# A one-layer token tower with routed experts: zeroing moved off the transfer queues, the expert tasks written out, TensorE kept busy before them

## The diff under test

`y_blocks` is zeroed by four memsets of VectorE instead of one transfer of SyncE. SyncE starts on its rear zeros at the first of the five tables instead of the last; the split of 40 and 24 between SyncE and ScalarE stays. The 128 tasks are written out on TensorE, ScalarE and VectorE with constant waits, and registers are read for 32 tasks at a time; SyncE keeps its loop. TensorE makes 26 products of 512 columns that nobody reads, after the biases and once GpSimd has four dispatch transfers left to issue. The output product of attention is made three batches behind instead of four, after the scores of the newer sequence, and what hangs on it moves a batch earlier.

```diff
@@ -62,15 +62,17 @@
     ROUTED = (4, 4, 4, 4)
     RC = len(ROUTED)
     FROM = [sum(ROUTED[:c]) for c in range(RC + 1)]
-    LATEST = B + 8
-    MOMENTS_AT = (7, 11, 15, 19)
-    OUT_AFTER = 4
+    LATEST = B + 7
+    MOMENTS_AT = (6, 10, 14, 18)
+    OUT_AFTER = 3
     PICKS = 4
     REGION = 2 * N
     ROWLEN = D + 4
     NB = N * PICKS // P
     NT = NE + NB
     RING = 16
+    TURN = 32
+    WARM, SPINS = 5, 26
     W_BUFS = 4
     PR = 8
     BY_SP = 5
@@ -387,15 +389,14 @@
                 ge(sp, "rows_kept", (it - 1) * RING + r + 1)
                 sp.dma_start(x_t[:, r, :], x_rows[bass.ds(row, P), :]).then_inc(s(f"tile_loaded{r}"), 16)
 
-            sp.wait_ge(s("table_ready"), TABLES)
-            sp.dma_start(y_blocks[:], pad_rows[:, 0:D].unsqueeze(1).broadcast_to([P, NB + 1, D])
-                         ).then_inc(s("blocks_zero"), 16)
+            sp.wait_ge(s("table_ready"), 1)
             for k in range(BY_SP):
                 sp.load(pad_regs, pad_at[0:1, k * PR:(k + 1) * PR])
                 for r in range(PR):
                     row = sp.snap(pad_regs[r], min_val=0, max_val=NE * REGION - P)
                     sp.dma_start(x_rows[bass.ds(row, P), :], pad_rows[:]).then_inc(
                         s("padded_first" if k < 2 else "padded_rest"), 16)
+            sp.wait_ge(s("table_ready"), TABLES)
             sp.load(row_regs, tab_r[0:1, 0:RING])
             sp.wait_ge(s("padded_first"), 16 * (5 + 2 * PR))
             for k in range(2):
@@ -516,6 +517,8 @@
                         nc.gpsimd.indirect_dma_start(
                             x_rows, bass.IndirectOffsetOnAxis(ap=pick_row[:, c % 2, q, j:j + 1], axis=0),
                             payload[:, c % 2, q, j, :], None).then_inc(s(f"dispatched{c % 2}"), 16)
+                        if c == RC - 1 and (ROUTED[c] - q) * PICKS - j == WARM:
+                            nc.gpsimd.memset(rows_done[:, 0:1], 0.0).then_inc(s("nearly_sent"), 1)
 
 
             scaled_in(1)
@@ -778,11 +781,11 @@
                 ins.then_inc(s("rank_ps"), 1)
 
             def batch(n):
-                if 0 <= n - OUT_AFTER < B:
-                    out_proj(n - OUT_AFTER)
                 if n < B:
                     scores_for_max(n, 0)
                     scores_for_max(n, 1)
+                if 0 <= n - OUT_AFTER < B:
+                    out_proj(n - OUT_AFTER)
                 if 0 <= n - 2 < B:
                     context_back(n - 2)
                 for c in due(n, LOGITS):
@@ PE, tasks @@
-            def tile_in(it, r):
-                pe.wait_ge(s(f"tile_loaded{r}"), it * 16 + 16)
-                nc.tensor.transpose(x_bank[r % 2][:, 0:128], x_t[:, r, 0:D], ident[:]).then_inc(s("xT_t_ps"), 1)
-
-            def tile_up(it, r):
-                pe.wait_ge(s("xT_t"), it * RING + r + 1)
-                pe.wait_ge(s("w1_now"), it * RING + r + 1)
-                w1 = w_now[:, r % W_BUFS, 0:FF].rearrange("d (p c) -> d c p", c=FC)
+            def task_in(t):
+                pe.wait_ge(s(f"tile_loaded{t % RING}"), 16 * (t // RING + 1))
+                nc.tensor.transpose(x_bank[t % 2][:, 0:128], x_t[:, t % RING, 0:D], ident[:]).then_inc(s("xT_t_ps"), 1)
+
+            def task_up(t):
+                pe.wait_ge(s("xT_t"), t + 1)
+                pe.wait_ge(s("w1_now"), t + 1)
+                w1 = w_now[:, t % W_BUFS, 0:FF].rearrange("d (p c) -> d c p", c=FC)
                 for k in range(FC):
-                    nc.tensor.matmul(h_bank[k][r % 2][:, 0:128], w1[:, k, :], xT_t[:, r % 2, :], start=True,
+                    nc.tensor.matmul(h_bank[k][t % 2][:, 0:128], w1[:, k, :], xT_t[:, t % 2, :], start=True,
...
-            def tiles(it, last):
-                lo = slice(it * RING, it * RING + RING) if isinstance(it, int) else bass.ds(it * RING, RING)
-                pe.load(regs, tab_e[0:1, lo])
-                for r in range(RING):
-                    if isinstance(it, int) and not last and r == 0:
-                        tile_down(it, 0)
-                        tile_in(it, 2)
-                        tile_up(it, 1)
-                        continue
-                    ahead(tile_in, it, r + 2, last)
-                    ahead(tile_up, it, r + 1, last)
-                    tile_down(it, r)
-
+            regs = [pe.alloc_register(f"expert_p{r}") for r in range(TURN)]
             pe.wait_ge(s("table_ready"), TABLES)
             pe.wait_ge(s("experts_in"), 16 * 2 * -(-(NE - LATE) // E))
             pe.wait_ge(s("bias_added"), NCH)
-            tile_in(0, 0)
-            tile_up(0, 0)
-            tile_in(0, 1)
-            tiles(0, False)
-            pe.wait_ge(s("experts_late"), 16 * LATES)
-            with pe.Fori(1, NT // RING - 1) as it:
-                tiles(it, False)
-            tiles(NT // RING - 1, True)
-
+            pe.load(regs, tab_e[0:1, 0:TURN])
+            pe.wait_ge(s("nearly_sent"), 1)
+            for i in range(SPINS):
+                nc.tensor.matmul(scores[:, 2, :], ones[:], ones[:].unsqueeze(1).broadcast_to([P, 4, P]), start=True,
+                                 stop=True)
+            task_in(0)
+            task_up(0)
+            task_in(1)
+            task_down(0)
+            task_in(2)
+            task_up(1)
+            for t in range(1, NT):
+                if t % TURN == 0:
+                    pe.load(regs, tab_e[0:1, t:t + TURN])
+                if t == RING:
+                    pe.wait_ge(s("experts_late"), 16 * LATES)
+                if t + 2 < NT:
+                    task_in(t + 2)
+                if t + 1 < NT:
+                    task_up(t + 1)
+                task_down(t)
@@ -1111,12 +1105,12 @@
                 nc.scalar.copy(combT[:], scores[0:NE, 0, :]).then_inc(s("combT"), 1)
 
             act.wait_ge(s("table_ready"), 1)
-            regs = [act.alloc_register(f"expert{r}") for r in range(RING)]
+            regs = [act.alloc_register(f"expert{r}") for r in range(TURN)]
             for c in range(NCH):
                 combT_copy(c)
-                k = BY_SP + c
-                if k * PR < NE:
-                    act.load(regs[0:PR], pad_at[0:1, k * PR:(k + 1) * PR])
+                if c < NCH - 1:
+                    lo = BY_SP * PR + c * PR
+                    act.load(regs[0:PR], pad_at[0:1, lo:lo + PR])
                     for r in range(PR):
                         row = act.snap(regs[r], min_val=0, max_val=NE * REGION - P)
                         act.dma_start(x_rows[bass.ds(row, P), :], pad_rows[:]).then_inc(s("padded_rest"), 16)
@@ -1130,48 +1124,34 @@
             act.wait_ge(s("dispatched1"), 16 * PICKS * sum(ROUTED[1::2]))
             nc.scalar.copy(experts[:, NE - LATE:NE, FF:FF + FC], b1_late[:]).then_inc(s("b1_late_here"), 1)
 
...
+            AHEAD = W_BUFS - 1
+
+            def w1_copy(t):
+                e = act.snap(regs[t % TURN], min_val=0, max_val=NE - 1)
+
+                ge(act, "hT0", t - W_BUFS + 1)
+                ge(act, "hT1", t - W_BUFS + 1)
+                nc.scalar.copy(w_now[:, t % W_BUFS, :], experts[:, bass.ds(e, 1), 0:FF + FC].squeeze(1)
                                ).then_inc(s("w1_now"), 1)
...
+            act.load(regs, tab_e[0:1, 0:TURN])
+            for t in range(AHEAD):
+                w1_copy(t)
+            for t in range(NT):
+                relu(t)
+                if t + AHEAD == RING:
+                    act.wait_ge(s("experts_late"), 16 * LATES)
+                    act.wait_ge(s("b1_late_here"), 1)
+                if t + AHEAD < NT:
+                    if (t + AHEAD) % TURN == 0:
+                        act.load(regs, tab_e[0:1, t + AHEAD:t + AHEAD + TURN])
+                    w1_copy(t + AHEAD)
@@ -1464,10 +1444,11 @@
                               ).then_inc(s("payload_ready"), 1)
 
             def batch(n):
+                if n < B:
+                    maxima(n, 0)
                 if 0 <= n - OUT_AFTER < B:
                     residual(n - OUT_AFTER)
                 if n < B:
-                    maxima(n, 0)
                     maxima(n, 1)
                 if 0 <= n - 2 < B:
                     normed_context(n - 2)
@@ -1575,61 +1556,51 @@
             for c in range(RC):
                 combine_weights(c)
             for c in range(NCH):
+                lo = c * (NB // NCH)
+                V.memset(y_blocks[:, lo:lo + NB // NCH + (c == NCH - 1), :], 0.0).then_inc(s("blocks_zero"), 1)
                 biases(c)
 
...
+            def summed_up(t):
+                b = dve.snap(regs[t % TURN], min_val=0, max_val=NB)
+                dve.wait_ge(s(f"tile_loaded{t % RING}"), 16 * (t // RING + 1))
+
+                ge(dve, "rows_kept", t)
+                V.tensor_tensor(block_rows[:, bass.ds(b, 1)], block_rows[:, bass.ds(b, 1)], x_t[:, t % RING, D:D + 1],
+                                ALU.add).then_inc(s("rows_kept"), 1)
+                dve.wait_ge(s("y_ps"), t + 1)
+
+                ge(dve, "y_summed", t)
```

(93 more changed lines are left out.)

## The program it belongs to

```python
def _L0_tok_ref(input_ids, token_table, pos_table, row_table, col_table, w_spatial, ln_gamma, ln_beta):
    ...
    x = tok_emb + pos_emb + spatial * mask
    x = (x - mu) * jax.lax.rsqrt(var + LN_EPS) * ln_gamma + ln_beta
    return x

def _L0_attn_ref(x, W_q, W_k, W_v, W_o, ln_gamma, ln_beta):
    ...                                   # 8 heads of 16, T = 128
    scores = jnp.einsum('bhtd,bhsd->bhts', Q, K) / scale
    attn = jax.nn.softmax(scores, axis=-1)
    ctx = jnp.einsum('bhts,bhsd->bhtd', attn, V)
    ctx = ctx.transpose(0, 2, 1, 3).reshape(B, T, D)
    y = jnp.einsum('btd,ed->bte', ctx, W_o) + x
    return (y - mu) * jax.lax.rsqrt(var + EPS) * ln_gamma + ln_beta

def _L0_ffn_ref(x, g1, g2, W1, b1, W2, b2):       # 8 groups of 8 experts, the best 2 of each
    xt = x.reshape(-1, d)
    logits1 = xt @ g1
    v1, i1 = jax.lax.top_k(logits1, TOP_K_L1)
    ...
    logits2 = jnp.einsum('td,gde->tge', xt, g2)
    v2, i2 = jax.lax.top_k(logits2, TOP_K_L2)
    ...                                   # c1, c2: softmax of the picked logits, zero elsewhere
    h = jax.nn.relu(jnp.einsum('td,gedh->tgeh', xt, W1) + b1)
    y = jnp.einsum('tgeh,gehd->tged', h, W2) + b2
    group_out = jnp.einsum('tged,tge->tgd', y, c2)
    return jnp.einsum('tgd,tg->td', group_out, c1).reshape(B, S, d)

# x: (16, 128) token ids; every table float32, D = 128
h = _L0_tok_ref(x, ...)
h = h + _L0_attn_ref(_layernorm(h, axis=-1), ...)
h = h + _L0_ffn_ref(_layernorm(h, axis=-1), ...)
return h
```

## The kernel as it stood

| what | before |
|---|---|
| median of three runs | 385.9 us (385.64 to 388.02) |
| profiled execution | 386.14 us, span 384.2 us, mean granted TensorE clock 0.822 |
| busy share of the span | PE 70%, DVE 66%, POOL 46%, ACT 44% |
| first table of counts copied, all tables copied (DVE) | 153.68 us, 161.31 us |
| last dispatch transfer issued (POOL L516) | 181.46 us |
| 190 to 210 us | PE busy 2.83 of 20 us, granted clock 0.50, DMA share 0.98 |
| 210 to 234 us | PE busy 20.97 of 24 us, granted clock 0.79 |
| 234 to 256 us | PE busy 20.31 of 22 us, granted clock 1.00 |
| last task product to the end (PE L863, chain) | 360.49 us to 384.2 us |

### Profiler output for the unedited kernel

One profiled execution on the slowest core, in us unless ns is written; L12 is line 12 of the kernel. 1 busy time (PEld: TensorE's weight loads), 2 busy tenths in 40 slices (PEclk: granted clock), 3 DMA queues, 4 the chain that ended last, 5 costly groups with the idle time before them and its releaser, 6 DMA issues.

```text
span 384.2 us, 10475 instructions
## 1 busy us (share of the span) xinstructions
PE 269.6 (70%) x2472; PEld 226.1 (59%) x2473; DVE 254.7 (66%) x1008; ACT 169.0 (44%) x493; POOL 177.7 (46%) x322
## 2 busy tenths in 40 slices
PE   4978979999897332143320899989898999999600
PEld 1746656666665221022210798989898988989500
DVE  5765354799898968760000387878787878778546
ACT  1453654677485442000010265655565656556200
POOL 7024500203775777777000055535775756587400
PEclk9695999999898655555555599999999999999955
DMA  2799999800111111199997654333342433331096
GB/s 56 192 347 353 350 343 253 164 2 3 44 52 37 56 50 56 60 267 281 205 191 165 163 150 116 94 78 86 88 106 73 106 81 94 87 98 42 30 331 215
DMA packets 72683, 53.44 MB, mean 139 GB/s; under 512 B 7433, under 2 KB 68552, under 8 KB 72648
## 3 DMA queue, kind: packets, MB, share of 16 engines
q1 hardware_dynamic: 61722, 40.71, 40.6%
q0 software_dynamic: 4096, 8.53, 6.8%
q10 hardware_dynamic: 6830, 3.79, 4.6%
HBM read 30.46 MB, written 18.29 MB: 127 GB/s over the span
## 4 chain that ended last, share of the span: by engine, by line
PE 54%; DVE 20%; SPq 11%; issue 7%; DMA 3%; ACT 3%; POOL 1%; DVEq 0%; POOLq 0%; ACTq 0%
SPq L397 9%; PE scores L853 9%; PE routed L863 8%; PE context L863 7%; PE scores L846 4%; PE turned L853 4%; PE projected L853 4%; DVE h L1642 3%; PE scores L667 2%; DVE stage_area L1303 2%; PE scores L684 2%; DMA experts<-expert_outputs 1%; PE context L701 1%; SPq L394 1%; PE scores L687 1%
## 5 line engine op out<-in xcount | busy, mean ns | idle before, releaser
L1147 ACT ACTIVATE stage_area<-scores,stage_area 128x128 f32<-128x128 f32 x128 | 47.0, 367 | 71.4 <-PE scores L853 64.2
L516 POOL DMA_INDIRECT dispatched_rows<-experts,pick_row x64 | 63.5, 992 | 26.1 <-issue 18.6
L546 POOL DMA_INDIRECT expert_outputs<-stage_area,block_rows_i x64 | 64.0, 1001 | 18.6 <-POOL block_rows_i L544 17.5
L1140 ACT COPY stage_area<-experts 128x258 f32 x128 | 50.8, 399 | 8.6 <-DVE stage_area L1586 7.2
L853 PE MATMUL scores<-stage_area 128*128 128x128 f32 x256 | 54.0, 293 | 0.5 <-DVE stage_area L1582 0.5
L1582 DVE COPY stage_area<-scores 128x128 f32<-128x128 f32 x128 | 35.9, 281 | 25.3 <-PE scores L846 25.3
L846 PE MATMUL scores<-ident,stage_area 128*128 128x128 f32 x128 | 36.0, 281 | 22.0 <-DMA stage_area<-dispatched_rows 16.1
L541 POOL TENSOR_TENSOR rows_done<-block_rows,no_row 128x1 f32<-128x1 f32 x64 | 12.2, 191 | 70.1 <-DVE stage_area L1599 68.1
L853 PEld LDWEIGHTS scores<-stage_area 128*128 128x128 f32 x256 | 41.1, 201 | 2.8 <-DVE stage_area L1582 1.8
L863 PE MATMUL routed<-experts,stage_area 128*128 x256 | 40.3, 280 | 0.8
L863 PE MATMUL context<-experts,stage_area 128*128 x256 | 39.6, 277 | 0.0
(11 more groups left out here) (265 smaller groups left out, 570.6 us busy)
## 6 DMA issues: line engine op xcount, KB each, us to landing
experts<-in_L_ffn_W_dram SPq DMA_DIRECT2D x12, 1024.0 KB, 11.9
stage_area<-dispatched_rows SPq DMA_DIRECT2D x128, 66.0 KB
dispatched_rows<-pad_rows SPq DMA_DIRECT2D x4, 1056.0 KB, 14.3
stage_area<-pad_rows SPq DMA_DIRECT2D x1, 4160.0 KB, 23.4
experts<-expert_outputs SPq DMA_DIRECT2D x4, 1024.0 KB, 9.0
dispatched_rows<-pad_rows SPq DMA_DIRECT2D x41, 66.0 KB, 5.4
experts<-in_L_ffn_W_dram SPq DMA_DIRECT2D x2, 896.0 KB, 11.5
dispatched_rows<-pad_rows ACTq DMA_DIRECT2D x24, 66.0 KB
```

The costliest lines, as they stand in the source:

```text
L516: nc.gpsimd.indirect_dma_start(x_rows, bass.IndirectOffsetOnAxis(ap=pick_row[:, c % 2, q, j:j + 1], axis=0), payload[:, c % 2, q, j, :], N ...
L546: nc.gpsimd.indirect_dma_start(y_rows, bass.IndirectOffsetOnAxis(ap=block_rows_i[:, b:b + 1], axis=0), y_blocks[:, b, :], None).then_inc(s ...
L1140: nc.scalar.copy(w_now[:, r % W_BUFS, :], experts[:, bass.ds(e, 1), 0:FF + FC].squeeze(1)).then_inc(s("w1_now"), 1)
L1147: nc.scalar.activation(hT_t[:, r % 2, 0, :], h_bank[0][r % 2][:, 0:128], ACT.Relu, bias=w_now[:, r % W_BUFS, FF:FF + 1]).then_inc(s("hT0"), 1)
```

## A guess before measuring

The prediction saw the first task ending a long wait on transfers, then tasks at TensorE's pace. It summed 385.9 - 21 (earlier first task) - 4.5 (clock) - 8 (loop turns) to about 352 us, range 342 to 364.

## Timing with the edit

Faster: a run takes 3.6% less time than it did.

The changed kernel takes 372.8 us (median of four runs, 371.35 to 373.51) against 386.1 us (385.64 to 388.02). The ratio is 0.9641 with a 95% interval from 0.9596 to 0.9686: 3.6% faster, where 352 us had been forecast, in a range of 342 to 364. The profiled execution took 372.32 us, its span fell from 384.2 to 370.3 us, and the mean granted clock rose from 0.822 to 0.852.

What follows compares the result with a forecast made beforehand.

Steps and rivals of the forecast that it cites:

- three register loads stay, at perhaps 1.5 each: 8 us gained: At the task loop's turns: 1.8 us lost at each of seven boundaries, replaced by three register loads; 8 us gained.
- The first task: 5 us too early: Start of the 128 tasks: first task forecast near 191 instead of 212.41, 21 us gained.
- ScalarE's rear zeros and the bias steps end at 183: Before the first task: three groups of rear zeros and the bias step end near 183 instead of at 197.
- 8 us of spinning: Between bias steps and first task: 26 unread TensorE products take an estimated 8 us, the clock starting at its low level.
- ScalarE's first group was to start near 162: ScalarE before the first task: its rear zeros, done between the bias steps, start near 162.
- SyncE's zeros, to be out by 175: SyncE before the tiles: starting some 10 us earlier without the 4160 KB, its 40 rear zeros are out by about 175.
- through by then: Before the first task near 191: the dispatch, one batch earlier, is through by that time.
- The clock: 4.5 us forecast: First 16 tasks: spinning spares them the low clock, 16.5 us instead of 22.1, about 4.5 us gained.
- The transfer as the thing in the way: Before the first task: the 4160 KB zeroing transfer takes 23.4 us to land and shares DMA engines with the rear zeros.
- ScalarE's groups at about 5 us each once freed: ScalarE's rear zeros: eight take about 5 us without the big transfer, against 9.55 and 8.61 for the first two groups.
- the end after the last task: Kernel's end, behind the last of the 128 tasks: stays as it was.
- The way to the other side named in the forecast: 128 tasks: written-out instructions arrive slower, 1.35 us a task instead of 1.03, 41 us lost, about 394 us; slower 0.03.

## Review

### Why the prediction was wrong

**The main cause.** The change is 13.3 us faster by the medians because 4160 KB of zeros left the transfer queues, and the first task starts at 196.29 us instead of 212.41. Before, SyncE's first rear zero behind that transfer took 15.50 us to issue. With the transfer put back ahead of the rear zeros, and their start back behind the last table, the kernel took 389.5 us against 372.8, more than the 386.1 before. The early start was not tried alone; by an estimate it gives little, since SyncE was through with its zeros at 182.74 and then waited until 190.69. The change is not 34 us faster, because the tasks from the 16th output to the 128th, which were to gain about 8 us, lost 5.6 us (132.73 against 127.15). With the loops of 16 put back, they took 127.25 us again and the kernel 367.4; with VectorE's read of 32 registers moved ahead of its copy and relu it took 365.9. What the change made worse is the reads of registers: it made them longer and put them in a row.

**The step that failed: "three register loads stay, at perhaps 1.5 each: 8 us gained".** The forecast saw 1.8 us lost at each of seven loop turns and priced a turn of 32 below that, to be paid three times. At a turn three engines read the registers of the next tasks, and the loop branches and waits against registers. Fewer and longer reads save nothing: on VectorE a read took 0.77 us for 16 and 1.77 to 1.91 for 32. The 1.5 us forecast for a turn is less than VectorE's read alone. A turn showed as two gaps between outputs, 2.62 and 4.75 us where tasks otherwise follow at 1.03, so it lost 2.62 + 4.75 - 2 x 1.03 = 5.3 us. About 2 of these come from order: TensorE read first, VectorE waited for its products, and it began its own read only then; with VectorE's read moved ahead of its copy and relu the second gap was 2.71. Before, both read at the top of the turn, and a turn lost about 1.9 (1.4 + 2.6 - 2 x 1.03). Against 112 tasks at 1.03 us, 115.4 us, the stretch lost 11.8 us before and 17.4 after the change: three turns of 5.3, 5.1 and 5.3, and 1.7 of clock behind the second of them.

What a loop turn costs by itself is not settled. Written out with reads of 16, the stretch took 128.60 us, no less than the 127.25 in loops. But the two differ in the place of VectorE's read too. TensorE's gap at a turn was shorter written out (0.16 to 0.44 us against 0.53 to 1.00), and VectorE's read, 0.76 to 0.85 us, stood in the chain at each of the seven turns. An estimate from these: with that read out of the way the written-out stretch could be up to 7 x 0.77 = 5.4 us shorter. Written-out tasks with reads of 16 side by side were not run.

The Trainium skill, "DMA: Bandwidth & Descriptors", section "Latency and other measured facts", gives about 600 ns as the floor of a tensor_load. The trace agrees as far as it goes: the shortest read of 16 registers on VectorE was 0.76 us. The Trainium skill, "Runtime: NRT & Kernel Launch", section "Instruction fetch mechanics", says that a taken branch can stall the fetch and that this is one reason to unroll fully. The trace agrees in part: TensorE's gap at a turn was shorter written out, as above, but the stretch did not gain from it, 127.25 us in loops and 128.60 written out with reads of the same size. Whether fetching makes the difference in the gap, no run shows.

**The first task: 5 us too early.** The forecast had ScalarE's rear zeros and the bias steps end at 183, then 8 us of spinning, then the first task at 191; it came at 196.29. The path was right, its terms were off. ScalarE's first group was to start near 162, but it stands behind ScalarE's copy of the combine weights and started at 168.29 (before the change at 166.75); the three groups and the bias steps then took less than forecast and ended at 186.81. TensorE's read of 32 registers stood between them and the spinning and had been left out: from 186.82 to 189.33 TensorE did nothing the profile shows, 2.5 us. With reads of 16 the same gap was 1.64 us, and 0.24 in the loops, which read later. The spinning took 7.12 us instead of 8. SyncE's zeros, to be out by 175, ended at 182.74, which cost nothing since SyncE still had to wait. And the dispatch was not "through by then": GpSimd issued its last transfer at 181.03, hardly earlier than the 181.46 before, and the rows landed at 190.4, while ScalarE's late weights and the last rear zeros were under way on the same engines (the profile gives a DMA share of 1.19 from 180 to 190 us). SyncE waited for it until 190.69. So about 194.3 is the earliest for the first tile in this execution, whatever TensorE does (an estimate: 190.69 + the 3.65 us from request to first transposition seen without spinning). Whether the late weights or the zeros hold the last rows up was not tried.

**The clock: 4.5 us forecast, about 1 measured for the spinning.** The stretch from the first transposition to the 16th output shrank by 3.3 us, from 22.26 to 19.01. Without the 26 products it took 20.14 us, and with them but in loops of 16 it took 20.10: so 1.1 us goes with the spinning and 1.1 with writing out, and the rest was not traced. The kernel without them took 370.3 us against 372.8, so the spinning as a whole shows no gain. It ends at 196.45, about 2 us after the first tile can be there.

**What held.** The transfer as the thing in the way, with ScalarE's groups at about 5 us each once freed (4.20, 3.88 and 4.10 measured), and the end after the last task, unchanged (22.27 us against 22.38). The output product three behind was given no term, and with it four behind again the kernel took 371.3 us, the same within the intervals. The terms of the miss add up: of the 33.5 us forecast the profiled executions show 13.9 (span 384.2 to 370.3), and the missing 19.6 are 4.9 us at the start (16.1 gained instead of 21), 1.2 in the first 16 tasks and 13.6 in the rest, less 0.1 at the end. The way to the other side named in the forecast, instructions fed too slowly in written-out code, did not come: between turns the tasks follow at 1.03 us as before.

### What to carry to other kernels

Before unrolling a loop to save its turns, split the turn into its parts: where several engines read registers there, a longer read for more tasks took more than its share of time here, and what was saved came from its place, by letting the engines read at the same time. Zeroing that an idle engine can do in a few microseconds (four memsets of 1.8 us here) should not go through the transfer queues in a stretch where transfers end last. A warm-up of TensorE that ends after the data is there delays the work it is for, as the 2 us here, so look first for the wait that sets the data's arrival.

### What the runs showed of the hardware

- A read into registers from on-chip memory took 0.76 to 0.85 us for 16 and 1.77 to 1.91 us for 32 on VectorE in the written-out kernels, during which it did nothing else. TensorE stood idle for 1.34 to 1.42 us at a turn with a read of 32, for 0.16 to 0.44 at one with a read of 16 written out, and for 0.53 to 1.01 at one with a read of 16 in loops.
- A turn of 32 could cost clock as well. After the pause around 274 us in the changed kernel, where the reads of TensorE and VectorE at the turn to the third 32 tasks (1.34 and 1.91 us) follow one another, the four products of a task took longer in the chain, and the granted clock was 0.91 from 270 to 290 us:

```profile
274.16 1.91 DVEq L1602
...
276.89 0.25 DVE stage_area L1565
...
277.18 0.61 PE scores L856 x2
...
278.23 0.85 PE routed L866 x4
...
280.15 0.84 PE context L866 x4
```

  The four products took 0.85 us instead of 0.45, and two tasks followed at 1.86 and 1.91 us, about 1.7 us lost. It came near the same turn with the transfer put back and without spinning, and did not with the output product four behind, though its reads were the same, nor with VectorE's read moved or with reads of 16, where the pauses are shorter.
- Without the 26 products TensorE had been idle for 8.40 us before the first task at 196.31, and its clock was high again 4 to 5 us later (granted clock 0.50 from 196 to 200 us and 0.92 from 200 to 205; four products in 1.22 us at 198.55, in 0.61 at 201.28). Before the change, after 16.13 us of idleness, it took about 8 (0.79 from 210 to 234).
- Behind a transfer of 4160 KB on SyncE's queue, the issue of the next transfer of 66 KB took 15.50 us in the kernel before and 15.91 with the transfer put back. In the changed kernel 40 such issues together took 25.08.
- A memset of 128x2048 float32 took 1.76 us on VectorE.
